# A three-layer graph-attention kernel: weights turned on chip, score rows by transposes, 1/std behind the projections, and new orders of work

**Profile.** How to read it: one execution, slowest core, us unless ns; L and a number is a source line. 1 busy time by engine, 2 the same in 40 slices (tenths; PEclk the granted TensorE clock), 3 DMA queues, 4 the chain that set the end, 5 groups by cost and what they waited for, 6 DMA issues and landing times.

```text
span 113.8 us, 2575 instructions; the slowest of 8 cores (109.8 to 113.8 us)
## 1 busy us (share of the span) xinstructions
PE 101.2 (89%) x724; PEld 89.8 (79%) x724; DVE 83.5 (73%) x355; ACT 81.4 (72%) x231; POOL 56.5 (50%) x91
## 2 busy tenths in 40 slices
PE   5982599999999999999999999999999997796750
PEld 2320599879989999989889999999998996764430
DVE  6409026798737995489879887596878989999942
ACT  4032020499889998999998899977699448879870
POOL 6061500469830396999797667413406874002340
PEclk9998555899999999999999999999999999999998
DMA  2999998960000000000000000000000110000132
GB/s 51 177 259 298 261 272 204 334 218 10 0 0 0 9 0 0 3 3 6 0 0 0 0 6 0 0 6 0 6 0 0 46 46 0 0 9 0 49 138 92
DMA packets 6864, 7.12 MB, mean 63 GB/s; under 512 B 577, under 2 KB 6337, under 8 KB 6850
## 3 DMA queue, kind: packets, MB, share of 16 engines
q1 hardware_dynamic: 6850, 6.96, 22.4%
HBM read 5.91 MB, written 1.05 MB: 61 GB/s over the span
## 4 chain that ended last, share of the span: by engine, by line
PE 78%; issue 6%; ACT 5%; DVE 3%; DMA 3%; POOL 2%; ACTq 0%; DVEq 0%; POOLq 0%
PE bank L990 18%; PE bank L1079 13%; PE bank L966 12%; PE bank L1013 11%; PE bank L996 9%; PE bank L933 3%; PE bank L1060 3%; DMA x_in<-in_x 3%; PE bank L920 2%; PE bank L983 2%; PE bank L1131 2%; ACT p_d L528 2%; ACT r_d L622 2%; POOL xn_a L416 1%; PE bank L914 1%
## 5 line engine op out<-in xcount | busy, mean ns | idle before, releaser
L432 POOL TENSOR_SCALAR s_b<-s_b,inv_b 128x256 f32<-128x256 f32 x32 | 15.3, 496 | 12.1 <-DVE inv_b L799 12.1
L528 ACT ACTIVATE s_b<-s_b,min_b 128x256 f32<-128x256 f32 x32 | 16.0, 513 | 0.3 <-DVE min_b L716 0.3
L1079 PE MATMUL bank<-pT_b,xl 128*128 128x128 f32 x128 | 15.8, 275 | 0.0
L1079 PEld LDWEIGHTS bank<-pT_b,xl 128*128 128x128 f32 x128 | 15.0, 192 | 0.0
L420 POOL TENSOR_TENSOR h1T_lo<-h1T,h1T_hi 128x512 fp32r<-128x512 f32 x8 | 10.2, 1286 | 6.2 <-DVE h1T L810 6.1
L716 DVE CUSTOM_DVE_ANT_0 s_b<-bank,maskT 128x256 f32<-128x256 f32 x32 | 11.8, 420 | 0.7 <-ACT bank L540 0.6
L540 ACT ACTIVATE bank<-bank 128x512 f32<-128x512 f32 x20 | 10.7, 590 | 1.5 <-PE bank L1060 1.2
L404 POOL TENSOR_TENSOR rstd_a<-veps_a,minus_half 128x2 f32<-128x2 f32 x4 | 2.8, 699 | 15.5 <-DVE veps_a L740 15.5
L456 POOL TENSOR_TENSOR u_d<-u_d,y 128x256 f32<-128x256 f32 x6 | 4.6, 775 | 11.6 <-DVE u_d L889 11.6
L990 PE MATMUL bank<-w_hi,hT_hi_a 128*128 128x264 f32 (+1 forms) x32 | 10.2, 336 | 0.0
L503 ACT ACTIVATE pT_b<-bank 128x512 f32<-128x512 f32 x16 | 9.1, 598 | 0.7 <-PE bank L966 0.7
(11 more groups left out here) (145 smaller groups left out, 299.2 us busy)
## 6 DMA issues: line engine op xcount, KB each, us to landing
x_in<-in_x SPq DMA_DIRECT2D x4, 256.0 KB, 8.3
adjT<-in_adj_turned SPq DMA_DIRECT2D x4, 256.0 KB, 8.8
adj_d<-in_adj SPq DMA_DIRECT2D x4, 256.0 KB, 8.4
out_x<-u_d SPq DMA_DIRECT2D x8, 128.0 KB, 1.7
s_b<-in_w SPq DMA_DIRECT2D x1, 512.0 KB, 6.3
s_b<-in_w_turned SPq DMA_DIRECT2D x1, 512.0 KB, 9.5
u_b<-in_w_turned SPq DMA_DIRECT2D x1, 512.0 KB, 9.8
h1T<-in_w SPq DMA_DIRECT2D x1, 512.0 KB, 10.8
```

The lines of the kernel that those rows point to most:

```text
L432: last = nc.gpsimd.tensor_scalar(s[:, n, h, :], s[:, n, h, :], inv_b[b % 2][:, n, h:h + 1], 1.0, ALU.mult, ALU.mult)
L528: last = nc.scalar.activation(dst[:, i, :], src[:, i, :], ACT.Exp, bias=bias[:, i:i + 1], scale=-1.0, accum_out=sums[:, i:i + 1])
L1079: last = nc.tensor.matmul(to, xl[b % 2][:, k, h * F:(h + 1) * F], pT_b[b % 2][:, n, h, k, :], start=(k == 0), stop=(k == KC - 1))
```

**Starting point.**

| what | value |
|---|---|
| time, median of 3 executions | 115.05 us (113.88 to 115.1) |
| span of the profiled core | 113.8 us |
| spans of all cores | 109.8 to 113.8 us |
| core 6: span, mean granted clock | 109.8 us, 0.984 |
| cores 0, 1, 2, 5, 7: spans, mean granted clock | 111.8 to 112.6 us, 0.950 to 0.953 |
| TensorE busy (of the profiled core) | 101.2 us (89%) |
| VectorE / ScalarE / GpSimd busy | 83.5 / 81.4 / 56.5 us |
| share of the chain that ended last: TensorE / issue / ScalarE / VectorE | 78 / 6 / 5 / 3% |
| ScalarE's first pass over W1 starts (waits for its load) | 7.63 us |
| exponentials, layer 3 slopes: mean of one of 128x256 | 513 ns, 489 ns |

**Task.**

```python
def gat_layer(x, mask, W, a_src, a_dst, bias, concat):
    xl = (x @ W).reshape(B, N, H, F)
    asrc = jnp.einsum('bnhf,hf->bnh', xl, a_src)
    adst = jnp.einsum('bnhf,hf->bnh', xl, a_dst)
    e = jax.nn.leaky_relu(asrc[:, :, None, :] + adst[:, None, :, :], 0.2)
    e = jnp.where(mask[..., None], e, NEG_INF)
    attn = jax.nn.softmax(e, axis=1)
    out = jnp.einsum('bsdh,bshf->bdhf', attn, xl)
    ...
def first(adj, h):            # L0
    mask = (adj > 0) | eye
    h = elu(gat_layer(h, mask, W1, ...concat=True))
    return gat_layer(h, mask, W2, ...concat=False)
def second(h, adj, W, a):     # L1
    Wh = h @ W
    e = leaky_relu(e_src[:, :, None] + e_dst[:, None, :], 0.2)
    attention = softmax(where(adj > 0, e, NEG_INF), axis=2)
    kth = top_k(attention, 16)[0][:, :, -1:]
    attention = where(attention < kth, 0.0, attention)
    return elu(attention @ Wh)

x = x + first(adj, relu(layernorm(x)))
x = x + second(relu(layernorm(x)), adj, ...)
```

**Patch.**

- W1 turned isn't loaded any more: eight transposes turn W1 in two PSUM banks, ScalarE and VectorE copy one bank each. W1 comes in two loads, and the turned adjacency of batch 0 comes ahead of x of batch 1.
- GpSimd only centres x; the factor 1/std is applied where the projections leave PSUM. Relu allows it, since the factor is positive.
- In layers 2 and 3 the source terms of a batch are turned by two transposes of a column spread to 128 columns. ScalarE adds the target term as a bias and applies the slope: one instruction per half, from that bank, to SBUF in layer 2 and to PSUM in layer 3.
- Layer 1's scores are laid out one bank per head instead of one per half and head of a pair.
- The last addition of y is made to relu's result, before the exponential's part is added.
- 13 + 5 warming products become 13 + 4 + 4 + 4 + 4 in five places, and the orders of TensorE, VectorE, ScalarE and GpSimd are new.

```diff
 
 ORDER = {
     "pe": """
-        warmA@0 xnT_a0.0@0 xnT_a1.0@1 b1@2 wa1@3 xnT_a0.1@4 xnT_a1.1@5 xlHB0.0@6 xlLB0.0 xlHB1.0@7 xlLB1.0
-        xlHA0.0@0 termsT_a.0@1 xlHA1.0@3 xlLA0.0 xlLA1.0 t_b.0@2,6,1,7 xlHB0.1@4 xlHB1.1@0 xlLB0.1 warmB@3 wa2@3
-        xlHA0.1@5 xlLA0.1 xnT_a0.2@2 xnT_a1.2@6 xnT_a0.3@1 xlLB1.1 wa3@7 xlHA1.1@5 xlLA1.1 xlHA0.2@3
-        termsT_a.1@2 pT_bB0.0@4 pT_bA0.0@0 xlLA0.2 pT_bA1.0@6 xlHB0.2@2 xlLB0.2 t_b.1@5,7,0,4 pT_bB1.0@6
...
+        xlHB1.1@5 xlLB0.1 xnT_a0.2@2 xlLB1.1 xlHA1.0@4 xlLA1.0 wa2@0 xlHA0.1@3 xlHA1.1@7 xlLA0.1
+        termsT_a.1@5 xnT_a1.2@4 w2_sums@0 xlLA1.1 t_b.1@1,6,5,3 pT_bA0.0@7 pT_bB0.0@0 xlHB0.2@2 xlHB1.2@4
+        xlLB0.2 wa3@0 pT_bA1.0@7 o_bA0.0@1 xlLB1.2 o_bB0.0 pT_bB1.0@6 xlHA0.2@3 xlLA0.2 o_bA1.0@5
+        termsT_a.2@0 xnT_a0.3@7 o_bB1.0 pT_bA0.1@6 pT_bA1.1@1 xl_cH0.0@2 xl_cL0.0 t_b.2@4,6,3,0 pT_bB0.1@7
...
+        bn_a.0 aggr_a.0 veps_a.0 less_a.0 setup_dve hT_lo_a0.0 w1T_outB w1_lo bn_a.1 aggr_a.1 wa1_lo
+        hT_lo_a1.0 bn_a.2 veps_a.1 less_a.1 aggr_a.2 parts_a0.0 parts_a1.0 bn_a.3 less_a.2 aggr_a.3
+        xl_outB0.0 xl_outB1.0 xl_outA0.0 hT_lo_a0.1 hT_lo_a1.1 negT.0 e_bA0.0 e_bA1.0 parts_a0.1 inv_bA0.0
...
-WARM = {"warmA": 13, "warmB": 5}
+WARM = {"warmA": 13, "warmB": 4, "warmC": 4, "warmD": 4, "warmE": 4}
...
-            sp.dma_start(w1_sb, w1.rearrange("(k p) n -> p k n", p=P)).then_inc(in_w1, 16)
+            for k in range(KC):
+                sp.dma_start(w1_sb[:, k], w1[k * P:(k + 1) * P, :]).then_inc(in_w1[k], 16)
             sp.dma_start(att_sb[:], att).then_inc(in_att, 16)
             sp.dma_start(b1_in[:], b1.rearrange("(o d) -> o d", o=1)).then_inc(in_b1, 16)
+            load(0, adjT, adj_turned, in_adjT)
             load(1, x_in, x, in_x)
-            sp.dma_start(w1T, w1_turned.rearrange("(h f) k -> f h k", f=F)).then_inc(in_w1T, 16)
-            load(0, adjT, adj_turned, in_adjT)
             load(2, x_in, x, in_x)
             load(3, x_in, x, in_x)
...
-            def normalise(b, n, dst, src, less, scale, scale_done, turned, done):
-
-                pool.wait_ge(scale_done, whole(b))
+                inverse_spread(b, veps_d, rstd_d, veps_d_done, (wh_done,), rstd_d_done)
+
+            def centre(b, n, dst, src, less, less_ready, turned, done):
+
+                pool.wait_ge(*less_ready)
                 wait(pool, turned, half(b, n, 2))
-                nc.gpsimd.tensor_scalar(dst[b % 2][:, n, :], src[:, n, :], less[b % 2][:, n:n + 1],
-                                        scale[b % 2][:, n:n + 1], ALU.add, ALU.mult).then_inc(done, 1)
+                nc.gpsimd.tensor_scalar(dst[b % 2][:, n, :], src[:, n, :], less[b % 2][:, n:n + 1], 1.0, ALU.add, ALU.mult).then_inc(done, 1)
 
             def low(dst, full, hi, done):
                 nc.gpsimd.tensor_tensor(dst, full, hi.bitcast(F32), ALU.subtract).then_inc(done, 1)
...
             def add_d_step(b, n):
 
-                pool.wait_ge(elu_done, half(b, n))
-                u = u_d[b % 2][:, n, :]
-                nc.gpsimd.tensor_tensor(u, u, y[b % 3][:, n, :], ALU.add).then_inc(out_done, 1)
+                pool.wait_ge(r_d_done, half(b, n))
+                r = r_d[b % 2][:, n, :]
...
+            def w1T_out():
+                act.wait_ge(w1T_mm, 1)
+                nc.scalar.activation(w1T[:, 0:2, :].rearrange("p h k -> p (h k)"), banks_of("w1T", None, None)[0], ACT.Copy).then_inc(w1T_done[0], 1)
+
             def b1_out():
+                act.wait_ge(fills_done, 1)
                 act.wait_ge(b1_mm, 1)
-                nc.scalar.activation(b1_row[:], banks_of("b1", None, None)[0], ACT.Copy).then_inc(b1_done, 1)
+                nc.scalar.activation(b1_row[:], banks_of("b1", None, None)[0], ACT.Prelu, bias=ones[:, 0:1].bitcast(F32), scale=1.0,
+                                     alpha=1.0).then_inc(b1_done, 1)
...
@@ -539,25 +546,25 @@
 
                 return nc.scalar.activation(t, t, ACT.Prelu, bias=0.0, scale=SLOPE, alpha=1 / SLOPE)
 
-            def l_b_step(b, n):
-
-                act.wait_ge(t_b_mm, half(b, n))
-                for two in banks_of("t_b", None, b)[2 * n:2 * n + 2]:
-                    last = slope(two)
-                last.then_inc(l_b_done, 1)
-
-            def l_c_step(b):
-
-                act.wait_ge(t_c_mm, whole(b))
-                slope(banks_of("t_c", None, b)[0]).then_inc(l_c_done, 1)
+            def l_b_of(b, i):
+
+                act.wait_ge(t_b_mm[i], whole(b))
+                for h in PAIRS[i]:
+                    last = slope(banks_of("t_b", None, b)[h])
+                last.then_inc(l_b_done[i], 1)
+
+            def l_c_step(b, n):
+
+                act.wait_ge(r_c_mm, whole(b))
+                wait(act, pT_c_mm, half(b, n, 2))
+                nc.scalar.activation(s_c[b % 2][:, n, :], banks_of("r_c", None, b)[0][:, 0:N], ACT.Prelu, bias=ends_c[b % 2][:, n, 1:2],
+                                     scale=1.0, alpha=1 / SLOPE).then_inc(l_c_done, 1)
 
             def l_d_step(b, n):
 
                 act.wait_ge(r_d_mm, whole(b))
-                act.wait_ge(target_d_done, half(b, n))
-                wait(act, p_d_done, half(b, n, 2))
-                nc.scalar.activation(s_d[b % 2][:, n, :], banks_of("r_d", None, b)[0][:, 0:N], ACT.Prelu, bias=target_d[b % 2][:, n:n + 1],
-                                     scale=-SLOPE, alpha=1 / SLOPE).then_inc(l_d_done, 1)
+                nc.scalar.activation(banks_of("r_d", None, b)[1 - n][:, (1 - n) * N:(2 - n) * N], banks_of("r_d", None, b)[0][:, 0:N], ACT.Prelu, bias=ends_d[b % 2][:, n, 1:2],
+                                     scale=1.0, alpha=1 / SLOPE).then_inc(l_d_done, 1)
 
             def pT_out(b, n, i):
                 act.wait_ge(pT_b_mm[i], half(b, n))
...
             def wh_out_step(b, n):
-                act.wait_ge(target_d_done, half(b, n))
+                act.wait_ge(ends_d_done, half(b, n))
                 wait(act, o_d_mm, half(b, 1, 2))
-                evacuate(wh[b % 2][:, n, :], banks_of("whH", n, b)[0][:, 0:D3], wh_done)
...
+            def w1T_out():
+                dve.wait_ge(w1T_mm, 2)
+                nc.vector.tensor_copy(w1T[:, 2:4, :].rearrange("p h k -> p (h k)"), banks_of("w1T", None, None)[1]).then_inc(w1T_done[1], 1)
+
...
-                dve.wait_ge(b2_done, 1)
-                for n in range(NC):
-                    last = nc.vector.tensor_copy(parts_c[:, n, 4:5], c_sum[:])
-                last.then_inc(b2_done, 1)
-                dve.wait_ge(b2_done, 2)
-                for n in range(NC):
-                    last = nc.vector.tensor_tensor(parts_c[:, n, 5:6], c_sum[:], parts_c[:, n, 4:5].bitcast(F32), ALU.subtract)
-                last.then_inc(b2_done, 1)
...
             def parts_a_step(b, n):
                 if b == 0 and n == 0:
                     dve.wait_ge(parts_set, 2)
-                make_parts(b, n, parts_a, banks_of("xlHB", n, b)[0][:, GW:W1 - GW], H, xlB_mm, (termsT_a_mm, whole(b, 1)), hi_a_done, parts_a_done)
+                dve.wait_ge(xlB_mm, half(b, n))
+                dve.wait_ge(rstd_a_done, whole(b))
+                wait(dve, termsT_a_mm, whole(b, 1))
+                place = [parts_a[:, n].rearrange("p (g r) -> p g r", r=PART)[:, :, r:r + 3 * 32 + 1:32] for r in (0, 1)]
+                cols = banks_of("xlHB", n, b)[0][:, GW:W1 - GW].rearrange("p (g h) -> p g h", h=H)
+                scale = rstd_a[b % 2][:, n:n + 1]
+                nc.vector.tensor_scalar(place[0], cols, scale, None, ALU.mult).then_inc(hi_a_done, 1)
+                dve.wait_ge(hi_a_done, half(b, n))
+                nc.vector.scalar_tensor_tensor(place[1], cols, scale, place[0].bitcast(F32), ALU.mult, ALU.subtract).then_inc(parts_a_done, 1)
 
             def xl_outA(b, n):
                 dve.wait_ge(xlA_mm, half(b, n))
+                dve.wait_ge(rstd_a_done, whole(b))
                 wait(dve, o_b_mm[0], half(b, 1, 2))
                 if b == 0:
                     dve.wait_ge(b1_done, 1)
-                nc.vector.scalar_tensor_tensor(xl[b % 2][:, n, 0:GW], banks_of("xlHA", n, b)[0][:, 0:GW], 1.0, b1_row[:, 0:GW],
-                                               ALU.add, ALU.add).then_inc(xlA_done, 1)
+                nc.vector.scalar_tensor_tensor(xl[b % 2][:, n, 0:GW], banks_of("xlHA", n, b)[0][:, 0:GW], rstd_a[b % 2][:, n:n + 1], b1_row[:, 0:GW],
+                                               ALU.mult, ALU.add).then_inc(xlA_done, 1)
 
             def xl_outB(b, n):
...
+            def ends_c_step(b, n):
+
+                dve.wait_ge(xl_c_mm, half(b, n))
+                wait(dve, l_c_done, half(b, n, 2))
+                if b == 0:
+                    dve.wait_ge(b2_done, 2)
+                nc.vector.scalar_tensor_tensor(ends_c[b % 2][:, n, :], banks_of("xl_cH", n, b)[0][:, D2:D2 + 2], -SLOPE, ends_c_less[:],
+                                               ALU.mult, ALU.add).then_inc(ends_c_done, 1)
 
             def e_c_step(b, n):
-                dve.wait_ge(l_c_done, whole(b))
```

(108 more changed lines are left out.)

283 lines of the change are left out of this document (131 added, 152 removed).

**Estimate beforehand.** The prediction took TensorE as the bound, busy for all of the 68 us from 24 to 92. It summed 115.05 - 6 (start) - 2 (middle) - 1.5 (tail) to 105.5 us, range 102 to 110, faster with a chance of 0.9.

**Outcome.** The kernel now needs 8.2% less time.

The changed kernel takes 105.09 us (median of 4, 104.69 to 105.22) against 114.53 us before (median of 4); the ratio is 0.918, with a 95% interval of 0.913 to 0.923. An eight-core program shows two states, a fast and a slow one; medians here are over all executions, ratios over those in the fast state alone. The spans of its cores lie between 102.3 and 103.3 us; before they lay between 109.8 and 113.8.

What follows compares the result with a forecast made beforehand.

Steps and rivals of the forecast that it cites:

- The start: Before the middle: first projection 5 us earlier without the load of W1 turned, clock kept worth 2 more; 6 us counted.
- The middle: TensorE's busy stretch, 24 to 92 us: 0.80 us less per batch, about 3 for four; 2 counted, ScalarE the next bound.
- The tail: Behind the middle: earlier layer 3 of batch 1, centring not waiting for the power, earlier last addition; 1 to 2 us off.
- The way to the other side: New orders put steps ahead of their inputs; bank waits between TensorE and ScalarE eat the gain: 117 us; slower, chance 0.06.

**Why the prediction was right, and which of its terms were not.**

The prediction gave 105.5 us, 102 to 110, and the kernel took 105.09. The bound it named (TensorE in the long middle stretch) and the direction held. The sum came out because errors in its terms nearly cancelled, which is luck.

**What made the kernel faster.** The kernel became faster by 5.4 us because TensorE's cheaper instructions left room in its saturated middle stretch and the new orders put layer 3 of batch 1 into it, out of the tail; and by 3 to 5 us more, on the slowest core, because TensorE no longer waits for the load of W1 turned and keeps its clock. The span of the slowest core went from 113.8 to 103.3 us. 5.1 us lie ahead of the first score products of layer 1 (22.04 to 16.91 us), and 5.6 us behind the last product of layer 2 (23.06 to 17.44 us); the stretch between is as long as before (68.70 and 68.95 us). From the first score products on, every core of the old kernel took 91.7 to 91.9 us and every core of the changed one 86.4 to 86.6; the start differs from core to core (17.96 to 22.04 us before, 15.86 to 16.91 after).

With every changed instruction kept, and layer 3 of batch 1 (with the projection of batch 2 for that layer) put back behind layer 2, the kernel took 114.1 us. A wait of 3.3 us that this placing brought, and a fallen clock, are in that; with the old tail's 23.0 us it would still be 4.3 us slower from the first score products on. Two more parts of the change act in the tail, the centring that doesn't wait for 1/std and the earlier last addition. They stayed in that kernel, and its tail was longer than the old one; what each is worth there wasn't run.

**The start, forecast at 6 us, measured 5.1.** The step was that wa1 (the products of W1 turned and the attention vectors, behind which every projection stands) would no longer wait for W1 turned, which would bring the first projection 5 us forward, and that the warming products would keep the clock, for another 2 us. The first of these held as forecast: wa1 begins at 10.01 instead of 12.70 us and takes 1.84 instead of 3.54, and the first projection begins at 11.72 instead of 16.85 us. The second left nothing: from the first projection to the first score products it takes 5.19 us, as before. The clock was kept there, but other steps stand there now, the spread of b1 and warming products among them. The old kernel with 16 empty products in its wait for W1 turned shows the two causes apart. With the clock kept it takes 6.34 us from wa1 to the first score products; it had taken 9.34 on the slowest core, and the changed kernel takes 6.90. So 2.7 us are the earlier wa1, 3.0 the clock, and 0.6 are lost to the steps in between.

The earlier wa1 and the clock are both a matter of how late a load comes. With W1 turned loaded as before in the changed kernel, the cores that got it after a wait of 0.55 or 0.97 us took 103.4 and 103.2 us, hardly longer than with the transposes. A core that had waited 1.18 us began wa1 as early (9.76 us), ran at half clock soon after, and took 107.4; one that waited 2.57 us, until 11.66, took 106.5. With the later warming products left out the kernel took 111.5 us; one core that ran at half clock for 14.2 us took 109.3, one that did for 3.9 us took 102.9, and one that did for 3.3 us took 104.3, so the length at half clock alone doesn't give the price. The time is that of the slowest core, so what an uneven load does to one core of eight is paid in full. In the old kernel with the 16 empty products, the one execution of four in which all cores kept the clock took 112.25 us, about 2 less than the kernel before; in the others one core fell, and the median didn't move (114.21 against 114.4).

The Trainium skill, page "TensorE: Matmul & The Clock Gate", section "Part 1: The HAM clock gate (the "warmup" mystery)", says that the gate has two levels, 1.2 and 2.4 GHz; the windows here agree (1.00 or 0.50 wherever a window lies inside one level). The same section puts the cost of the ramp, the first stretch at the lower level, at under 1% of a typical kernel's span. What these runs show is another case, a fall after the clock had been up, and it cost more: 102.9 against 109.3 us on two cores of one execution.

**The middle, forecast at 2 us, measured -0.3 as a stretch.** The step was that 0.80 us less per batch on TensorE would shorten the saturated stretch, with ScalarE as the next bound. The saving was there and larger: the eight score products of layer 1 went from 0.88 to 0.44 us per batch as well, as four of them now run side by side instead of two, so it was 1.24 us per batch, 5.0 in all, of which about 3.5 lie in the middle (four batches of layers 1 and 2, one of layer 3). But the stretch didn't shrink, as layer 3 of batch 1 moved into it. ScalarE didn't become the bound: it was busy for 62.5 of 68.95 us, TensorE for 68.5, and 3.5 us of empty products added to TensorE made undisturbed cores (mean clock 0.99 or more) take 105.4 to 106.1 us, about 3 us longer: in the new orders TensorE's work still sets the pace. In the old orders such a saving is worth less: with about 4.8 us of products left out of the old kernel, its fastest cores went from 110.0 to 108.3 us. The 2.6 us of them that stand in the middle made it 1.7 us shorter; the 2.2 us in the tail brought nothing, and it stayed at 23.0. At that price the 3.5 us would have given about 2.2 in the old orders (an estimate), close to the term of 2: what failed is that the prediction left them in the middle, where the new orders spent them on work of the tail.

In the old kernel two of the eight products run side by side, in the changed one four. Issuing them by pairs of heads, as the old kernel did, left them fast (2.1 us in all instead of 3.8) and the time at 104.94 us, so the order isn't the cause. The wait and the old layout, in which two heads share a bank, went together, and no run parts them. On why the old layout had that wait, only a page can be cited: the Trainium skill, page "PSUM — Partial Sum Buffer", section "PSUM bank collisions raise a hardware error", says that products from different row tiles may not write one bank at the same time. No run here shows it.

**The tail, forecast at 1 to 2 us, measured 5.6.** This is the term that was mis-sized. The prediction named the earlier layer 3 of batch 1 and didn't work out what leaves the tail with it: 4.2 us of TensorE's work (15.54 to 11.30) and 4.3 of VectorE's (18.39 to 14.06) in a stretch where VectorE is the busiest engine. The two errors, 2.3 us too much in the middle and 4.1 too little in the tail, together with 0.9 too much at the start, nearly cancel. The first two belong together, as what the middle gave up is what the tail gained, but nothing in the prediction made them match. The sum of the measured terms is 10.5 us because the profiled execution of the kernel before had a late core; by the medians (114.53 to 105.09) it is 9.4.

**The way to the other side, 117 us by new waits, did not come, but it is real.** The changed instructions in the old orders took 128.4 us, on cores at a mean clock of 0.912 to 0.939 in the profiled execution, with 6.0 us of TensorE waiting for the columns of layer 3's source row. The old source row needed only the turned input; the new one needs both halves of the finished projection. In the one placing of them in the old orders that was run, the new instructions did not pay; it was made by hand, and a better one isn't excluded. How much of the gain belongs to instructions and how much to orders these runs don't split further.

**What to carry to other kernels.**

Where an engine is saturated in one stretch and half idle in the tail, work taken off it pays when the tail's work is moved into the room: ask of every saving which later step can start in it. Fill the waits of TensorE in the start with empty products and take away loads that arrive unevenly: a wait can cost more than its length, by the clock behind it, and the slowest of eight cores pays it. Don't fill more than the wait: 16 empty products ahead of wa1 in the old kernel kept the clock on most cores and let wa1 begin at 11.9 to 12.4 us, where it had begun at 9.95 to 11.56 on most without them. Before comparing cores, cut their spans at the begin of one step: in the old and in the changed kernel nearly all differences between cores lay ahead of the first score products. Before taking a clock's price from two cores, look at whether they also began the same step at the same time.

**What the runs showed of the hardware that was not expected.**

- A fall of the clock has no fixed price. In one execution of one program a core with 14.2 us at half clock took 109.3 us, one with 3.9 us took 102.9, and one with 3.3 us took 104.3.
- The same load let TensorE begin its first reader between 9.5 and 11.7 us on the eight cores, and the cores of that execution took 103.2 to 107.4 us; with the transposes in its place they took 102.3 to 103.3.
- Eight products of 4 rows by 256 columns take 0.44 us on four quarters of the rows, four of them side by side, 0.055 each, in either order of heads. In the old layout, with a wait for the first half between them, two ran side by side and they took 0.88.
